# Gathering an unbroken edge list of 1568 chunks, with border chunks summed once per node block

**Trace summary.** How to read it: one execution, slowest core, us unless ns; L and a number is a source line. 1 busy time by engine, 2 the same in 40 slices (tenths; PEclk the granted TensorE clock), 3 DMA queues, 4 the chain that set the end, 5 groups by cost and what they waited for, 6 DMA issues and landing times. The chain is left out here.

```text
span 8463.2 us, 128148 instructions
## 1 busy us (share of the span) xinstructions
PE 5938.2 (70%) x26169; PEld 4124.4 (49%) x26169; DVE 5712.4 (67%) x19082; ACT 2421.3 (29%) x8424; POOL 5743.5 (68%) x5670
## 2 busy tenths in 40 slices
PE   4366656999999999996566666666675666666664
PEld 3244435666666666664444444444444444444443
DVE  3788974888888888888555555555545555555556
ACT  0000002888888888883000000000030000000002
POOL 0267764777777777770677777777727777777775
PEclk9755558999999999998777888777798888888887
DMA  0000004333333333336444444444363444444444
GB/s 19 11 3 2 2 2 142 100 99 99 99 99 99 99 99 99 99 99 226 118 117 119 117 118 118 117 118 117 114 208 116 118 118 117 118 117 118 117 118 135
DMA packets 446223, 861.32 MB, mean 102 GB/s; under 512 B 110729, under 2 KB 279090, under 8 KB 446085
## 3 DMA queue, kind: packets, MB, share of 16 engines
q0 software_dynamic: 263072, 684.51, 28.8%
q1 hardware_dynamic: 143374, 137.38, 5.3%
q10 hardware_dynamic: 39703, 38.59, 1.3%
HBM read 766.06 MB, written 94.02 MB: 102 GB/s over the span
## 5 line engine op out<-in xcount | busy, mean ns | idle before, releaser
L1407 POOL DMA_INDIRECT rows_s<-through,wanted_s x3328 | 3151.2, 947 | 1052.1 <-issue 1012.3
L1872 PE MATMUL part_s<-rows_s,onehot_s 128*128 128x257 f32 (+1 forms) x6656 | 2254.3, 497 | 1633.2 <-DMA rows_s<-through,wanted_s 1626.8
L1872 PEld LDWEIGHTS part_s<-rows_s,onehot_s 128*128 128x128 f32 x6656 | 1553.2, 244 | 2255.1 <-issue 1490.6
L1407 POOL DMA_INDIRECT rows<-table,wanted x1760 | 1819.4, 1034 | 546.3 <-issue 530.3
L1902 DVE SCALAR_TENSOR_TENSOR acc<-part_s,share,acc 128x256 f32 x1664 | 805.4, 484 | 854.4 <-PE part_s L1872 819.8
L1905 DVE TENSOR_TENSOR acc<-acc,part_s 128x257 f32 x1664 | 704.7, 424 | 963.1 <-PE part_s L1872 940.3
L1841 ACT ACTIVATE own_T_s<-side_T_s 128x256 f32<-128x256 f32 x196 | 75.3, 384 | 3931.5 <-PE side_T_s L1853 3542.8
L1542 ACT ACTIVATE weighted<-rows,weighted 128x128 f32<-128x128 f32 x3520 | 1076.2, 389 | 14.2
L1590 PE MATMUL part<-weighted,onehot_g 128*128 128x258 f32 x3520 | 1036.8, 422 | 0.2 <-ACT weighted L1542 0.2
L1889 DVE TENSOR_SCALAR onehot_s<-ramp,spot 128x128 f32<-128x128 f32 x3328 | 1023.8, 308 | 0.0
L703 POOL DMA_INDIRECT list<-moved_w,address_w x416 | 633.0, 1522 | 341.2 <-DVE moved_w L943 154.2
(11 more groups left out here) (286 smaller groups left out, 6598.4 us busy)
## 6 DMA issues: line engine op xcount, KB each, us to landing
rows_s<-through,wanted_s POOLq DMA_INDIRECT x3328, 2.7
rows<-table,wanted POOLq DMA_INDIRECT x1760, 2.8
own<-table SPq DMA_DIRECT2D x14, 896.0 KB, 9.2
x<-total ACTq DMA_DIRECT2D x14, 896.0 KB, 8.4
through<-through_e ACTq DMA_DIRECT2D x14, 896.0 KB, 4.1
own_in_s<-x SPq DMA_DIRECT2D x98, 128.0 KB
rest<-own_r_s ACTq DMA_DIRECT2D x98, 128.0 KB
rest_m<-rest SPq DMA_DIRECT2D x14, 896.0 KB, 7.0
```

What stands on the lines that cost most here:

```text
L1407: pool.indirect_dma_start(out=k.rows[:, at, 0:width], out_offset=None, in_=table[:, :], in_offset=bass.IndirectOffsetOnAxis(ap=k.wanted[:, ...
L1872: pe.matmul(part[:, c, 0:WIDE], onehot[:, j % 4, c, :], k.rows[:, r * GROUP + c, 0:WIDE], start=True, stop=True).then_inc(summed, 1)
```

**Starting point.**

- median of 3 runs: 8464.31 us (8462.8 to 8470.23)
- profiled execution, its own time: 8464.96 us
- its span: 8463.2 us
- PE busy: 5938.2 us (70%), 26169 instructions
- DVE busy: 5712.4 us (67%), 19082
- ACT busy: 2421.3 us (29%), 8424
- POOL busy: 5743.5 us (68%), 5670
- granted TensorE clock, mean of the span: 0.842
- DMA: 861.32 MB, mean 102 GB/s

**Computes.**

```python
def _sage_conv(x, src, tgt, W_l, b_l, W_r):
    msgs = x[src]
    agg = jax.ops.segment_sum(msgs, tgt, num_segments=n)
    deg = jax.ops.segment_sum(jnp.ones(...), tgt, num_segments=n)
    agg = agg / jnp.maximum(deg, 1.0)[:, None]
    return agg @ W_l + b_l + x @ W_r
h = jax.nn.relu(_sage_conv(x, src, tgt, W_l1, b1, W_r1))
logits = _sage_conv(h, src, tgt, W_l2, b2, W_r2)
```

**Modification.**

- The plain list `in_order` becomes `list1`, stored as rows of 128 edges without a break at block borders: 200,000 edges are 1562.5 rows, rounded up to 49 turns, 1568 chunks (`CHUNK_LIST`). The neighbour-mean passes gather these, once each.
- A chunk that holds a border is multiplied and added once for each block that it touches. Each such use is an *item*; there are at most 1664, which is the number of items that PE and DVE work through, in 52 turns as before. For an item the places outside its block are set to 200 or more, which no column of the one-hot matrix equals.
- The slicing stage goes. A new stage, `build_items`, stands behind `window_sort`, `scatter` and a further clearing of semaphores. It makes, for each item, its chunk, block, and places, by compares of item numbers with block starts, 13 indirect DMAs of one list row each, masks and transposes; for each group of items the slots of its chunks and the last group of chunks that it needs; for each group of chunks how many items must be summed before its slots are free. The five tables are stored in DRAM, and `load_items` loads them ahead of the passes in place of `load_list(nc, k, 1)`.
- In a pass, ACT takes over the pacing: `here` waits for a group's gathers and raises `ready`, `want` waits until the items that use a group are summed and then writes `wanted`. It looks four groups ahead (`AHEAD`). PE loads five values per group of items into registers (slots, and the count of `ready` to wait for) and takes the rows from a slot given by a register.
- DVE gives up writing `wanted` and takes over the copy of the transposed own rows from ACT. The storing of the first pass's side results moves from ACT's queue to SP's, and SP issues both loads of a turn after both sides' results of the turn are out.
- In `sort_edges`, the steps for the second list's block numbers go, as does the padded form in `scatter`'s branch.

The diff, cut to its core:

```diff
@@ build_items, new (the stage's DVE program, the main steps)
+            after_all(dve.tensor_tensor(reached[:, :, :], item_f[:, :].unsqueeze(2).to_broadcast([P, SPANS, NB]),
+                                        items_start.unsqueeze(1).to_broadcast([P, SPANS, NB]), ALU.is_ge))
+            after_all(dve.tensor_reduce(found[:, 1, :], reached[:, :, :], X, ALU.add))
+            for j, at in ((0, 0), (1, 2), (2, 3)):
+                after_all(dve.tensor_tensor(product[:, :, :], reached[:, :, :],
+                                            rise_b[:, j, :].unsqueeze(1).to_broadcast([P, SPANS, NB]), ALU.mult))
+                after_all(dve.tensor_reduce(found[:, at, :], product[:, :, :], X, ALU.add))
+                if j == 0:
...
+                    dve.tensor_copy(chunk_i[:, :], found[:, 0, :]).then_inc(chunks_set, 1)
+                    for w in range(SPANS):
+                        last = dve.tensor_scalar(done_by[:, w, :], group_f[:, :], found[:, 0, w:w + 1], None, ALU.is_ge)
...
+            dve.wait_ge(own_in, 16 * SPANS)
+            after_all(dve.tensor_single_scalar(own_cut[:, :, :], own[:, :, :], LOC - 1, ALU.bitwise_and))
+            after_all(dve.tensor_copy(spots[:, :, :], own_cut[:, :, :]))
+            for bound, op in ((high, ALU.is_ge), (low, ALU.is_lt)):
+                after_all(dve.tensor_tensor(mask[:, :, :], lanes, bound.unsqueeze(2).to_broadcast([P, SPANS, P]), op))
+                after_all(dve.scalar_tensor_tensor(spots[:, :, :], mask[:, :, :], FAR_SPOT, spots[:, :, :], ALU.mult,
+                                                   ALU.max))
...
@@ gather_rows
-    with pool.Fori(1, TURNS[q]):
+    with pool.Fori(1, count):
...
@@ sage_pass, gpsimd
-            gather_rows(pool, k, 1, k.through[n], D, known, LEAD)
+            gather_rows(pool, k, TURNS_C, k.through[n], D, known, LEAD)
@@ sage_pass, sync
+            with sp.Fori(1, TURNS_C - 1) as i:
                 for s in range(SIDES):
-                    sp.wait_ge(own_read[s], i * 16)
-                    if n:
-                        sp.wait_ge(first_read[s], i * 16)
-                    sp.wait_ge(own_out, i * SIDES - SIDES + s + 1)
+                    keep(i * SIDES - SIDES + s, s, due_out[s])
+                for s in range(SIDES):
+                    again(s, due_read)
                     load(i * SIDES + s, s)
...
@@ sage_pass, scalar
+            def here(r):
+                act.wait_ge(k.gathered[r], due)
+                act.nop().then_inc(ready, 1)
+            def want(g, r):
+                act.wait_ge(summed, act.value_load(k.done_row[0:1, ds(g - RING, 1)], min_val=1, max_val=ITEMS))
+                act.activation(k.wanted[:, r * GROUP:(r + 1) * GROUP], k.row[:, ds(g * GROUP, GROUP)],
+                               ACT.Copy).then_inc(known, 1)
+            for r in range(AHEAD):
+                here(r)
+            with act.Fori(1, TURNS_C) as i:
+                for r in range(RING):
+                    if r == RING - AHEAD:
+                        act.reg_add(due, due, per)
+                    here((r + AHEAD) % RING)
+                    want(i * RING + r, r)
...
@@ sage_pass, tensor
             def step(i, j, first, last):
-                g, turn, r = slots(i, j)
-                pe.wait_ge(k.gathered[r], (k.turns_before + turn + 1) * (16 * GROUP))
+                g, _, _ = slots(i, j)
+                pe.load(regs, k.item_table[0:1, ds(g * REGS, GROUP)])
+                at = [pe.snap(reg, min_val=0, max_val=BODY - 1) for reg in regs]
+                pe.wait_ge(ready, pe.value_load(k.item_table[0:1, ds(g * REGS + GROUP, 1)], min_val=1,
+                                                max_val=GROUPS_C))
                 pe.wait_ge(hot, g + 1)
                 for c in range(GROUP):
                     wait(pe, added, g * GROUP - GROUP + c + 1)
                     pe.matmul(part[:, c, 0:WIDE], onehot[:, j % 4, c, :],
-                              k.rows[:, r * GROUP + c, 0:WIDE], start=True, stop=True).then_inc(summed, 1)
+                              k.rows[:, ds(at[c], 1), 0:WIDE], start=True, stop=True).then_inc(summed, 1)
...
@@ sage_pass, vector
-                if not last:
-                    r = j % RING
-                    dve.tensor_copy(k.wanted[:, r * GROUP:(r + 1) * GROUP],
-                                    k.row[:, ds((g + LEAD) * GROUP, GROUP)]).then_inc(known, 1)
                 s, at, b = side_of(i, j)
-                if at == STEPS - 1:
+                if at == 1:
+                    dve.wait_ge(own_turned, b + 1)
+                    dve.tensor_copy(own_T[:, :, :], side_T[:, 0:2, :]).then_inc(own_copied, 1)
+                elif at == STEPS - 1:
...
@@ build
-        load_list(nc, k, 1)
+        load_items(nc, k)
```

More of the change, by code:

```diff
@@ L135, in sort_edges @@
     PIECES = 4
-    WINDOWS = CHUNKS[1] // P
-    assert WINDOWS * P == CHUNKS[1] and all(n % PIECES == 0 for n in CHUNKS)
-    IN_ROWS = E // P + 2
+    assert all(n % PIECES == 0 for n in CHUNKS)
     sb = k.sb
-    k.block_row = [sb(f"block_row{q}", [1, CHUNKS[q] // MULTIPLE[q]], I32) for q in range(LISTS)]
+    k.block_row = sb("block_row", [1, CHUNKS[0] // MULTIPLE[0]], I32)
     with ExitStack() as c:
@@ L277, in _ @@
                 pe.wait_ge(base_set, 1)
-                for q in range(LISTS):
+                for q in range(1):
                     PIECE = CHUNKS[q] // PIECES
@@ L531, in sort_edges @@
+        s.in_order_in = in_order_in
         window_sort(nc, k, s)
         scatter(nc, k, s, 1, disorder_i)
+        clear_released(nc)
+        build_items(nc, k, edges_f, in_order_in)
 def tmp_in(nc, c, name, shape, dt):
@@ L1396, in slots, with gather_rows @@
     return i * RING + j, i + j // RING, j % RING
-def gather_rows(pool, k, q, table, width, ready, lead):
+def gather_rows(pool, k, count, table, width, ready, lead):
     due = pool.alloc_register("due_group" + table.name)
@@ L1419, in gather_rows, with block_values, turns @@
             gather(r)
-def block_values(eng, regs, k, q, g):
-    eng.load(regs, k.block_row[q][0:1, ds(g * len(regs), len(regs))])
+def block_values(eng, regs, row, g):
+    eng.load(regs, row[0:1, ds(g * len(regs), len(regs))])
     return [eng.snap(r, min_val=0, max_val=NB - 1) for r in regs]
-def turns(eng, q, step, tail=1):
+def turns(eng, count, step, tail=1):
     for j in range(RING):
         step(0, j, True, False)
-    with eng.Fori(1, TURNS[q] - tail) as i:
+    with eng.Fori(1, count - tail) as i:
         for j in range(RING):
             step(i, j, False, False)
-    for t in range(TURNS[q] - tail, TURNS[q]):
+    for t in range(count - tail, count):
         for j in range(RING):
-            step(t, j, False, t == TURNS[q] - 1)
+            step(t, j, False, t == count - 1)
 def gat_pass(nc, k):
@@ L1561, in _ @@
             score(0, 0)
-            turns(act, 0, step)
+            turns(act, TURNS[0], step)
             weigh(TURNS[0] - 1, RING - 1)
@@ L1616, in _ @@
                 turn_scores(0, 0, h)
-            turns(pe, 0, step)
+            turns(pe, TURNS[0], step)
             for c in range(GROUP):
@@ L1745, in _ @@
                 pass
-            turns(dve, 0, step)
+            turns(dve, TURNS[0], step)
             for _ in edge_power(TURNS[0] - 1, RING - 1):
@@ L1783, in sage_pass @@
         known = sem("known")
+        ready = sem("ready")
         hot = sem("hot")
@@ L1835, in _ @@
+            if not n:
+                for s in range(SIDES):
+                    sp.wait_ge(own_stored[s], 16 * TURNS_C)
         @block.scalar
         def _(act):
-            with act.Fori(1, NB // SIDES + 1) as i:
-                for s in range(SIDES):
-                    b = i * SIDES - SIDES + s
-                    act.wait_ge(own_turned, b + 1)
-                    act.activation(own_T[:, :, :], side_T[:, 0:2, :], ACT.Copy).then_inc(own_copied, 1)
-                    if n:
-                        continue
-                    act.wait_ge(own_out, b + 1)
-                    act.dma_start(block_rows(k.rest, b), own_r[:, s, :]).then_inc(own_stored[s], 16)
-                    act.wait_ge(own_stored[s], i * 16)
+            due = act.alloc_register(f"due_rows_s{n}")
@@ L1848, in _ @@
+            for r in range(AHEAD):
[6 more added lines that the diff above has]
+                    want(i * RING + r, r)
+            for r in range(AHEAD, RING):
+                here(r)
         @block.tensor
@@ L1930, in _ @@
                 dve.wait_ge(w_in, 32)
-            turns(dve, 1, step, SIDE_TAIL)
+            turns(dve, TURNS_I, step, SIDE_TAIL)
 UNIT = 7
```

465 lines of the change are left out of this document (271 added, 194 removed).

**Outcome.** The edit saved 3.5% of the run time.

Four runs of the changed kernel gave 8168.6 us in the median (8165.85 to 8175.01), four of the kernel before, beside them, 8463.56 us (8456.76 to 8470.23). The ratio is 0.9653, 95% interval 0.9636 to 0.9669: 295 us less. The profiled execution took 8167.22 us, its span is 8165.6 us, 297.6 less than the span of before (8463.2), at a mean clock of 0.844.

What follows compares the result with a forecast made beforehand. POOL's gathers, a count times a fixed price, were taken to bound the passes. -240.3 - 109.0 - 5.1 + 58.3 = -296.1 us against 8464.96 gave 8168.9 us, own range 8160 to 8192, overall 8155 to 8228.

Steps and rivals of the forecast that it cites:

- The bound: Neighbour-mean passes: POOL's gathers set the time, 946 ns in the middle plus 0.30 us between; PE and DVE have room.
- Gathers that go, -240.3: Both passes: 96 fewer gathers each, at 1.251 and 1.252 us, all on the path, save 240.3 us.
- The tail stays.: End of each pass: about 8 us after the gathers stay, since only the last item group needs the last chunk group.
- What must fit under POOL, 3.8 of 4.72 us: Passes: PE's and DVE's work per group of four items takes about 3.8 us, within the 4.72 POOL leaves.
- ACT's slack: Passes: ACT's index writing for POOL has 13 us left, so it waits for nothing unless PE and DVE lag.
- SP's later load: Passes: side 0's own rows load later; PE stalls at worst 0.3 us per group, put at nothing.
- Sorting, -109.0 and -5.1: Sorting: the slicing stage goes, 109.0 us; the second list's steps in the stage before it go, 5.1 us.
- `build_items`, +58.3: New stage ahead of the passes plus 0.5 of added clearing: one chain costing 58.3 us, bounds 52 to 80.
- POOL's slowing beside DVE: In `build_items`: DVE's work beside the 13 gathers lengthens them by 0 to 7 us, taken as 3.5.
- The rival of compares that set POOL's price: Passes: DVE's compares hold up gathers, 0.24 us each, so savings are 97 us per pass; 8215 us, chance 0.04.
- The items' loop as the bound: Passes: PE's in-line register loads at low clock make 5.7 us per group; 8987 us, chance 0.05.
- The other rivals: Item loop bites in part, 8247, chance 0.07; new stage costs 109 us, 8220, 0.06; gathers not shortened, 8409, 0.01.

Runs made afterwards that it cites:

- the shortened kernel of before: Kernel before with 49 turns per pass in place of 52, old pacing and sorting stage kept, last 96 chunks left out: 8272.3 us, ratio 0.9712 to before.
- the held-back run: Changed kernel with DVE waiting in `build_items` for the 13 gathers before its own work: 8181.01 us, ratio 0.9665 to the kernel before; the stage took 66.7 us.
- the second and third lots: Groups of follow-up kernels run together: four beside the kernel before at 8468.35 us, then three beside it at 8465.5 us.

**Why the prediction came out as it did.**

The forecast was 8168.9 us, 8168.6 were measured, and the likeliest case, POOL's count of gathers, is what happened. Its steps did not all hold.

- **The bound.** Right. The price of a gather is 946 ns and 0.30, PE's idle time is still ended by landings, and both the kernel with 1664 gathers and the shortened kernel of before confirm that the passes go with the gathers, to some 5 us of each.
- **Gathers that go, -240.3.** The price held with the old pacing (242.7 us in the two passes). In the changed kernel the passes gave 231.6. First to last fell by 117.7 and 119.0 us rather than 120.1 and 120.2: the price rose from 1.2509 to 1.2525, and from 1.2521 to 1.2529 us, times 1567 gaps 2.5 and 1.2 us.
- **"The tail stays."** This step failed. The prediction said that the last group of items needs the last group of chunks as before, and the one before it only chunk 1562. It didn't think of pad items, which stand in that group too and count on to chunk 1564. Two groups of items then follow the last landing: +1.8 and +3.4 us. Nor did it ask what ended the tail of before, which was POOL's own drain, with DVE done 0.6 and 1.2 us earlier. A further group costs 2.5 us at the upper level of the clock and more at the lower. The kernel that clamps the pads' chunk shows that their wait is part of it, 0.8 us in the first pass at the same level of the clock; what is left of its tail is that three groups of items queue behind the last useful landing.
- **What must fit under POOL, 3.8 of 4.72 us.** It fits, but the margin was thinner than its sum says. PE's load of the slots was put at 0.49 us by a row of one value; measured 338/1007/1408 ns, 832 of them, with a second load of 307 and 0.17 for the arithmetic:

```profile
L1979 PEldq TENSOR_LOAD <-item_table x832: 338/1007/1408, 3995.9 to 8096.7; - x167
...
L1981 PEldq TENSOR_LOAD <-item_table x832: 301/307/688, 3996.5 to 8097.9; - x167
```

  Three steps are 1.5 us, where the prediction had 1.3. They ran ahead of the matmuls and cost nothing that shows. On DVE one more compare per item costs 3 and 8 us per pass and two more 28 and 20, through longer gathers, before DVE is the bound; with four more it is. The other terms, ACT's slack and SP's later load, were rightly nothing: no wait for ACT beyond the 0.3 between gathers, and no change with the own rows loaded at once.
- **Sorting, -109.0 and -5.1.** Measured -109.1 and -5.0.
- **`build_items`, +58.3.** Measured 55.5, and the added clearing's 0.5 is less than what the stage after it varied by. The chunk numbers were out after 11.7 us (forecast 11.1); first to last gather 17.4 us. POOL's slowing beside DVE was 2.4 us for 3.5, read off from the held-back run, and a gather with DVE still cost 1.25 us and not the 1.31 of the slicing stage. The four long mask steps were as their row said. The stores took 6.1 us (1214.7 to 1220.8) of the 6.5; the 2.7 for the second large one had no row behind it.
- **What offset the misses.** The passes gave 8.7 us less than forecast. Against that stand 3.6 us in `window_sort`, which the change doesn't touch and which took 979 to 983 us in the second and third lots, 2.3 in the stage of the items, 2.1 in the clearings and `project`, 1.0 in the list's load and 1.2 in all others: 10.2 us. So the span fell by 297.6 for 296.1 forecast, and that it came so near is luck; the steps themselves were good to some 9 us.
- **The rival of compares that set POOL's price** falls as priced: the median gather is as long as before, and without compares a pass is 5 us shorter from first gather to last, not 399. But its mechanism exists. Gathers begun beside long instructions of DVE ended 0.1 to 0.8 us after those, all were short with DVE held back, and with one, two and four more compares per item the gathers of the first pass grew by 2, 16 and 94 ns in the mean, up to single ones of 2.44 us. The Trainium skill, SBUF — State Buffer, section "Who interferes with whom", says that DVE's two-port copies, casts and compares shut GpSimd out for a whole instruction, and that DVE instructions with two operands in SBUF contend with GpSimd's reads. The stretched gathers of this case agree with both halves: one beside a shift and a cast, two beside a product of two SBUF operands, none begun beside a reduction. Why it costs the passes 5 us and no more is argued and not shown: their compares are short (0.2 us apart) with gaps between, and the price per compare grew as the gaps went.
- **The items' loop as the bound**, at 8987 us, didn't come. The run with four more compares shows it, on DVE more than on PE, where the prediction looked for it.
- **The other rivals.** No pause between gathers was longer than 0.31 us, so the items' loop didn't bite in part either (8247). The new stage took 55.5 us and not 109 (8220), and the gathers did go (8409).

**What to carry to other kernels.**

A loop whose engine issues one indirect DMA per step costs its count times a fixed price; cut the count first, and then ask what the next engine's time per group is, and what that engine's work does to the gathers beside it: here 0.8 us more per group on DVE was already felt and 1.6 cost 20 to 28 us per pass, with DVE still idle 12 to 18% of the time. A wait that a view lists is to be divided by its count before it is called a wait. Compute what the last groups of a padded list wait for from the actual indices, pads included. Once the end of a pass is the work behind the last useful landing, gathers taken off the end bring nothing. Tails of two runs are to be compared at the same clock.

**What the runs showed of the hardware.**

- The length that the trace gives for a small DVE compare (0.28 us, 128x128 fp32) is longer than its share of DVE's time: in a row they start 0.2 us apart. Prices for DVE's load should be read from starts.
- A gather of 128 rows of 1 KB takes POOL, in the mean of the first and the second pass, 945.0 and 945.2 ns with no compares beside it, 947.8 and 948.2 with one per item, 949.8 and 954.0 with two, 964.1 and 960.6 with three, and 1041.7 and 965.3 with five. Up to three the pauses between gathers stay at 0.305 us. With five, gathers of up to 2.44 us came in runs, and others locked to DVE's period of 1.31 us. In the second pass with five POOL waits most, and its gathers are shorter than in the first; why isn't settled.
- A load of four table values into PE's registers took 1.007 us in the median where a load of one took 0.307; on DVE a load of four took 0.345 before the change.
- POOL's drain at the end of a pass was done 7.5 us after the start of its last gather in the kernel before, and 6.9 us after it in the changed one.
